# Masking the probabilities with one GpSimd select per step instead of adding a mask to the transposed scores on TensorE

**Profiler page.** How to read it: one execution, slowest core, us unless ns; L and a number is a source line. 1 busy time by engine, 2 the same in 40 slices (tenths; PEclk the granted TensorE clock), 3 DMA queues, 4 the chain that set the end, 5 groups by cost and what they waited for, 6 DMA issues and landing times.

```text
span 376.8 us, 6131 instructions
## 1 busy us (share of the span) xinstructions
PE 362.8 (96%) x2267; PEld 281.0 (75%) x2288; DVE 221.3 (59%) x462; ACT 173.1 (46%) x313; POOL 87.4 (23%) x74
## 2 busy tenths in 40 slices
PE   7998999999999999999999999999999999999993
PEld 4886866677766766667777788888888888888882
DVE  3778676777447685753558755434533543456666
ACT  5567435566345756693443443224343432223332
POOL 9715320000011001594000132244443223000000
PEclk9999999999999999999999999999999999999997
DMA  7500000000000095000000052222012200001012
GB/s 260 201 0 0 2 4 6 0 5 2 5 0 5 0 312 198 6 3 3 2 0 0 2 169 86 83 83 81 26 60 83 83 0 0 2 0 50 36 56 83
DMA packets 8921, 18.82 MB, mean 50 GB/s; under 512 B 960, under 2 KB 2240, under 8 KB 8896
## 3 DMA queue, kind: packets, MB, share of 16 engines
q1 hardware_dynamic: 7328, 15.34, 11.7%
q10 hardware_dynamic: 1568, 3.15, 2.5%
HBM read 16.12 MB, written 2.10 MB: 48 GB/s over the span
## 4 chain that ended last, share of the span: by engine, by line
PE 90%; DVE 4%; DMA 2%; ACT 1%; issue 1%; SPq 1%; DVEq 0%
PE bank L385 80%; PE bank L434 5%; PE bank L523 3%; DMA wqkv_raw<-w_qkv 1%; DMA QT<-max_rows 1%; PE bank L542 1%; PE bank L568 1%; DVE qkv_rows L903 1%; SPq L271 1%; PE bank L479 0%; DVE stats L1091 0%; DVE y L1089 0%; DVE neg_max L925 0%; DVE mag L1037 0%; DVE q_int L1086 0%
## 5 line engine op out<-in xcount | busy, mean ns | idle before, releaser
L385 PE MATMUL bank<-x1T_hi,gate_up_hi 128*128 128x512 f32 x176 | 68.7, 390 | 0.6 <-issue 0.6
L385 PE MATMUL bank<-x1T_hi,gate_up_lo 128*128 128x512 f32 x176 | 68.5, 389 | 0.0
L385 PE MATMUL bank<-x1T_lo,gate_up_hi 128*128 128x512 f32 x176 | 68.5, 389 | 0.0
L751 ACT ACTIVATE probs<-bank 128x512 f32<-128x512 f32 x96 | 50.4, 598 | 38.7 <-PE bank L385 38.6
L1048 DVE TENSOR_TENSOR val<-silu_g,bank 128x512 f32<-128x512 f32 x22 | 15.1, 687 | 60.1 <-PE bank L385 58.1
L385 PE MATMUL bank<-QT,KT 128*128 128x256 f32 (+1 forms) x128 | 44.4, 419 | 0.5 <-DMA QT<-max_rows 0.5
L933 DVE TENSOR_REDUCE neg_max<-bank 128x2 f32<-128x512 f32 x64 | 40.9, 678 | 2.3 <-PE bank L385 2.3
L364 POOL TENSOR_TENSOR gate_up_lo<-gate_up_raw,gate_up_hi 128x1024 fp32r<-128x1024 f32 x11 | 27.2, 2482 | 63.2 <-ACT gate_up_hi L762 63.2
L833 ACT ACTIVATE sign<-val 128x512 bf16<-128x512 f32 x22 | 13.9, 631 | 60.2 <-DVE val L1048 60.2
L385 PE MATMUL bank<-KT,QT 128*128 128x512 f32 (+1 forms) x128 | 39.6, 409 | 1.3 <-DVE qkv_rows L903 1.3
L385 PEld LDWEIGHTS bank<-x1T_hi,gate_up_hi 128*128 128x128 f32 x176 | 33.0, 188 | 7.6 <-issue 1.0
(11 more groups left out here) (109 smaller groups left out, 641.6 us busy)
## 6 DMA issues: line engine op xcount, KB each, us to landing
gate_up_raw<-w_gate_up SPq DMA_DIRECT2D x11, 512.0 KB, 3.5
w_down_raw<-w_down SPq DMA_DIRECT2D x11, 256.0 KB, 3.8
x<-x_tok ACTq DMA_DIRECT2D x1, 2048.0 KB, 12.5
out<-y SPq DMA_DIRECT2D x8, 256.0 KB, 2.0
wqkv_raw<-w_qkv SPq DMA_DIRECT2D x4, 384.0 KB, 5.0
xT_raw<-xT SPq DMA_DIRECT2D x1, 1024.0 KB, 4.9
wo_raw<-w_o ACTq DMA_DIRECT2D x1, 1024.0 KB, 5.2
xT_raw<-xT SPq DMA_DIRECT2D x4, 128.0 KB, 5.1
```

Of the source, the lines that this page charges most:

```text
L385: return nc.tensor.matmul(out, lhsT, rhs, start=start, stop=stop, skip_group_check=shared)
L751: nc.scalar.activation(dst, src, ACT.Exp, scale=SCALE).then_inc(exp_done, 1)
```

**Starting point.**

- median of 3 runs: 379.08 us (379.03 to 380.14)
- span of the profiled execution: 376.8 us
- TensorE busy: 362.8 us (96%)
- TensorE weight loads busy: 281.0 us (75%)
- VectorE busy: 221.3 us (59%)
- ScalarE busy: 173.1 us (46%)
- GpSimd busy: 87.4 us (23%), 74 instructions
- chain that ended last: TensorE 90%, VectorE 4%, DMA 2%
- matmuls with `early_queries`, 128x256 and 128x512 bf16: 93 recorded, 24.4 us busy, first at 53.4 us, last at 189.7 us

**Computes.**

```python
scores = jnp.einsum('bhqd,bhkd->bhqk', q, k) * scale
mask = jnp.triu(jnp.full((t, t), -jnp.inf, dtype=scores.dtype), k=1)
scores = scores + mask
attn = jax.nn.softmax(scores, axis=-1)
out = jnp.einsum('bhqk,bhkd->bhqd', attn, v)
```

**Modification.** Each of the 32 steps loses three matmuls with `early_queries` (256, 256 and 512 columns), and the tile, its memset and its select at the start go. GpSimd sets to 0 the probabilities of keys later than the query, in blocks 0 and 1 of `probs` (128x1024 elements, float32), after the third exponential of the step; `pv` waits for that select in place of the exponentials. GpSimd's order is made anew: its low parts of stacks and weights and its additions to `x1` are laid into iterations behind the selects.

```diff
+            def select(e):
+                p = probs[:, e % 2, 0:2].rearrange("p b j q -> p (b j) q")
+                pool.wait_ge(exp_done, 3 * (e + 1))
+                nc.gpsimd.affine_select(out=p, in_=p, compare_op=ALU.is_ge, fill=0.0, base=0,
+                                        pattern=[[0, 2 * REP], [1, P]], channel_multiplier=-1).then_inc(masked, 1)
-            for tt in range(TT):
+            for tt in range(TTH):
                 stack_lo(tt)
...
-            for c in range(C):
-                pool.wait_ge(wo_hi, c + 1)
-                nc.gpsimd.tensor_tensor(wol[:, c, :], wo_raw[:, c, :], woh[:, c, :].bitcast(F32),
-                                        ALU.subtract).then_inc(wo_lo, 1)
...
+            for i in range(STEPS + LAG2):
+                if i >= LAG2:
+                    select(i - LAG2)
+                if i in qkv_behind:
+                    stack_lo(qkv_behind[i])
+                if WO_AT[0] + 1 <= i <= WO_AT[0] + C:
+                    c = i - WO_AT[0] - 1
+                    pool.wait_ge(wo_hi, c + 1)
+                    nc.gpsimd.tensor_tensor(wol[:, c, :], wo_raw[:, c, :], woh[:, c, :].bitcast(F32),
+                                            ALU.subtract).then_inc(wo_lo, 1)
+                if i >= STEPS + LAG2 - TT:
+                    tt = i - (STEPS + LAG2 - TT)
...
+                    nc.gpsimd.tensor_tensor(x1[:, tt, :], x1[:, tt, :], bo_rows[:, :], ALU.add).then_inc(x_bo, 1)
...
-                    mm(bank[3 + a][:, :], KT[:, a, g, bh * T:bh * T + P], q, True, False, True)
-                    mm(bank[3 + a][:, :].rearrange("p (h c q) -> p h c q", h=2, c=2)[:, :, 0, :], identity_bf[:, :],
-                       early_queries[:, 0:2, :], False, True, True).then_inc(st_done, 1)
+                    mm(bank[3 + a][:, :], KT[:, a, g, bh * T:bh * T + P], q, True, True, True).then_inc(st_done, 1)
                 if s:
                     pe.wait_ge(exp_done, 3 * s)
-                mm(bank[5][:, :], identity_bf[:, :], early_queries[:, :, :].rearrange("p h q -> p (h q)"), True, False, True)
                 for a in range(2):
-                    last = mm(bank[5][:, a * T:(a + 1) * T], KT[:, a, g, bh * T + P:bh * T + T], q[:, :, P:T], False, a == 1, True)
+                    last = mm(bank[5][:, a * T:(a + 1) * T], KT[:, a, g, bh * T + P:bh * T + T], q[:, :, P:T], True, True, True)
                 last.then_inc(st_done, 1)
 
             def pv(s):
 
                 b, g, bh = at(s)
-                pe.wait_ge(exp_done, 3 * (s + 1))
+                pe.wait_ge(masked, s + 1)
```

More of the change, by code:

```diff
@@ L80, in layer @@
         later_keys = keep("later_keys", [P, REP, P], BF16)
-        early_queries = keep("early_queries", [P, REP, P], BF16)
         bo_rows = keep("bo_rows", [P, D], F32)
@@ L164, in layer @@
         max_t, max_hi, max_lo = sem("max_t"), sem("max_hi"), sem("max_lo")
-        st_done, exp_done, pv_done = sem("st_done"), sem("exp_done"), sem("pv_done")
+        st_done, exp_done, masked, pv_done = sem("st_done"), sem("exp_done"), sem("masked"), sem("pv_done")
         o_out, o_t, sum_inv, o_norm = sem("o_out"), sem("o_t"), sem("sum_inv"), sem("o_norm")
@@ L310, in _ @@
             nc.gpsimd.memset(later_keys[:, :, :], 0.0).then_inc(zeroed, 1)
-            nc.gpsimd.memset(early_queries[:, :, :], 0.0).then_inc(zeroed, 1)
-            pool.wait_ge(zeroed, 4)
+            pool.wait_ge(zeroed, 3)
             for m in (identity, identity_bf):
@@ L315, in _ @@
                                         pattern=[[-1, P]], channel_multiplier=1).then_inc(consts, 1)
[L316 to L319, removed]
+            nc.gpsimd.affine_select(out=later_keys[:, :, :], in_=later_keys[:, :, :], compare_op=ALU.is_ge, fill=MASKED,
+                                    base=0, pattern=[[0, REP], [-1, P]], channel_multiplier=1).then_inc(consts, 1)
             nc.gpsimd.memset(q_stack[:, :, :, EXTRA:W4], 0.0).then_inc(consts, 1)
@@ L325, in _ @@
             nc.gpsimd.memset(v_ones[:, :, :, HD:2 * HD], 1.0).then_inc(consts, 1)
+            pool.wait_ge(consts, 8)
+            nc.gpsimd.memset(KT[W4:P, 0, :, :].bitcast(F32), 0.0).then_inc(consts, 1)
             pool.wait_ge(consts, 9)
-            nc.gpsimd.memset(KT[W4:P, 0, :, :].bitcast(F32), 0.0).then_inc(consts, 1)
+            nc.gpsimd.memset(KT[0:W4, 1, :, :].bitcast(F32), 0.0).then_inc(consts, 1)
             pool.wait_ge(consts, 10)
-            nc.gpsimd.memset(KT[0:W4, 1, :, :].bitcast(F32), 0.0).then_inc(consts, 1)
-            pool.wait_ge(consts, 11)
             def stack_lo(tt):
@@ L350, in _ @@
                                                 ALU.subtract).then_inc(x2_lo, 1)
-            for c in range(C):
-                pool.wait_ge(wo_hi, c + 1)
-                nc.gpsimd.tensor_tensor(wol[:, c, :], wo_raw[:, c, :], woh[:, c, :].bitcast(F32),
-                                        ALU.subtract).then_inc(wo_lo, 1)
[L355 to L358, removed]
+            for i in range(STEPS + LAG2):
[10 more added lines that the diff above has]
+                    tt = i - (STEPS + LAG2 - TT)
+                    if tt == 0:
+                        pool.wait_ge(x1_in, 16)
+                        pool.wait_ge(bias_in, 32)
+                    nc.gpsimd.tensor_tensor(x1[:, tt, :], x1[:, tt, :], bo_rows[:, :], ALU.add).then_inc(x_bo, 1)
             def gate_up_lo(t, slot):
@@ L577, in _ @@
             qkv(2)
-            pe.wait_ge(consts, 11)
+            pe.wait_ge(consts, 10)
             pe.wait_ge(q_biased, 1)
@@ L716, in stack_hi @@
                 else:
-                    act.wait_ge(consts, 11)
+                    act.wait_ge(consts, 10)
                 act.wait_ge(q_biased, tt + 1)
@@ L914, in copy_stacks @@
                 if tt == 0:
-                    dve.wait_ge(consts, 11)
+                    dve.wait_ge(consts, 10)
                 for j in copied_by(tt)[1]:
```

**Estimate beforehand.** The prediction took TensorE to set the attention stage's pace, busy 26.47 of 27.00 us. From 379.1 us it took 14.4 us of matmuls and added 2.2 us for the maxima: about 367 us, stated as 367.2 us, range 364.0 to 371.5 us.

**Effect.** Run time went down by 2.5%.

The kernel after takes 369.60 us, median of 4 runs (369.01 to 370.32); the kernel before took 379.16 us beside it (379.03 to 380.14). The ratio is 0.9745 with a 95% interval of 0.9728 to 0.9762, so 9.6 us or 2.5% less. The prediction said 367.2 us with a range of 364.0 to 371.5 us. The profiled execution took 369.34 us, with a span of 367.6 us.

A forecast was written before the change was run, and what follows sets the result against it.

The forecast's parts named there:

- The gain for a step: In each attention step, removing the three mask matmuls saves TensorE 0.45 us, 14.4 us in 32 steps.
- the share by columns: In a step's transposed scores, 1,024 of 2,560 columns removed, which is 0.54 us of 1.35 us.
- The length of the select: On GpSimd in each step, the added select of 1,024 elements per partition takes 1.1 us, at 0.89 ns an element.
- After the attention nothing changes: Behind the attention stage, the kernel's time stays as it was; no cost charged there.
- so it is off the path: In a step, the 1.1 us select fits between the exponentials and the value matmuls, where some 2.2 us stay.
- the 2.2 us that the prediction reckoned: Room for the select between a step's last exponential and its value matmuls, with the 0.7 us wait taken off.
- The maxima's wait: Maxima travelling by DMA: shorter steps lengthen TensorE's 0.53 us wait by up to 0.9 us, two or three places, 2.2 us.
- All on the path: In the attention stage, the saving of all 32 steps, 14.4 us, counts in full.
- The feared slower end: In the 32 steps, a float32 select of 3.7 us makes GpSimd the pace, near 385 us; chance of slower 0.04.

**Why the prediction was right, and which terms were off.**

**Main cause.** The kernel is 9.6 us faster because TensorE, which paces the attention stage, no longer runs the 96 matmuls that added the mask. With these matmuls put back and the select kept the kernel took 380.15 us against 369.6 us. A plain step fell from 3.49 to 3.02 us: its transposed scores take 0.87 us in place of 1.35 us. For 32 steps that is 15.0 us.

**The gain for a step was right.** The prediction took 0.45 us, 14.4 us in all, a little below the share by columns (0.54 us). It measured 0.47 us.

**The length of the select was right.** It was taken as 1.1 us by a line through two selects of the setup (292 ns for 128 elements, 634 ns for 512), bf16 and float32 alike. It measured 1,092 ns for 1,024 float32 elements. That the data type matters little could be read before, at least for short selects: the setup's two selects of 128 elements, one bf16 and one float32, took 292 ns each.

**"After the attention nothing changes" and "so it is off the path" failed.** The select is off the path in every plain step: from the last exponential to the value matmuls there were 2.04 us, close to the 2.2 us that the prediction reckoned, and 0.9 us of them stayed free. But with the selects taken out the kernel took 367.6 us, 2.0 us less. The prediction compared the select only with the room in one plain step, and left out what the new work does to the rest of GpSimd's queue:

- At the end of attention GpSimd's low parts of the first two weight tiles now start at 183.52 us, behind all selects, 5.0 us before the last output transposes; in the kernel before they started at 169.05 us, 29.9 us before them. There they hit VectorE's normalisations, which took 2.13 and 2.18 us in place of 0.55 us, and everything behind them on VectorE came late: 1.2 us. With these two instructions moved up the kernel took 368.0 us and the normalisations 0.55 and 0.54 us. This was the largest cost of the select.
- In iteration 32, which has no new scores and so is short, the select came behind an addition to x. The exponentials ended at 155.74 us and the select started at 156.32 us, and the value matmuls waited 0.63 us. Without the selects the iteration takes 2.75 us in place of 3.44 us. The timeline of the kernel after (start, us, engine, operation):

```profile
155.08 1.28 POOL L369 TENSOR_TENSOR x<-x,bo_rows 128x512 f32<-128x512 f32 x1
...
156.32 1.09 POOL L344 TENSOR_SCALAR_AFFINE_SELECT probs<-probs 128x1024 f32<-128x1024 f32 x1
...
157.47 0.86 PE L396 MATMUL bank<-probs,v_ones 128*32 128x256 f32 x16 [0.63 <-POOL probs L344]
```

- The first value matmuls, in short steps too, waited 0.48 us for the first select.

**The maxima's wait was named but mis-sized.** The prediction charged 2.2 us for two or three places where the maxima come by DMA too late. There was one, iteration 26: its wait grew from 0.53 to 1.54 us, and the two shorter steps ahead of it gave nothing, 1.0 us lost. Elsewhere two steps of 3.0 us are long enough. The reason is not the length of the round trip: with a 2 MB load moved behind the arrival the iteration took 3.02 us in place of 4.83 us, and the kernel 368.0 us. The sign to read was that this one wait stood in a stretch where the DMA share was 1.00 (142 to 146 us), while iteration 10, with the same two plain steps ahead, had no wait.

**Four steps gave nothing, which the prediction missed.** "All on the path" counted 32 steps. Iterations 14, 15, 22 and 23 take 6.07, 6.17, 6.06 and 6.17 us with or without the mask matmuls, 1.9 us not gained. Behind the transposes of the stacks, the next scores wait until VectorE and ScalarE have copied the last bank, and the transposed scores only fill that time. The timeline of the kernel after:

```profile
79.00 0.58 ACT L245 CAST KT<-bank 64x512 fp32r<-64x512 f32 x1
79.11 0.69 DVE L245 CAST KT<-bank 64x512 fp32r<-64x512 f32 x1
...
80.07 0.47 PE L396 MATMUL bank<-KT,QT 128*128 128x512 f32 x1 [0.45 <-DVE KT L245]
```

TensorE idles 0.45 us there, about what the removed matmuls had taken. With the mask matmuls put back TensorE had no such wait, and the iterations took 6.07, 6.17, 6.06 and 6.17 us again; no run changed the copies themselves.

**The sum.** 15.0 us, less 1.9 (four steps with copies), 1.0 (maxima), 0.9 (iteration 32: the 0.4 us by which it grew and the 0.47 us it should have gained; by the kernel without selects 0.7 us of this is the select's), 0.5 (first value matmuls) and 1.2 us (end of attention), is 9.5 us; the medians differ by 9.6 us and the spans of the two profiled executions by 9.2 us. The prediction's sum was 12.2 us (366.9 us; the forecast then said 367.2 us): the cost was 5.5 us, not 2.2 us. Its mechanism for the gain was right, but that the time came within 2.4 us of the forecast is in part luck: 4.5 us of cost were missing (four steps, iteration 32, first value matmuls, end of attention), and the maxima charged 1.2 us too high and the gain taken 0.6 us too low made up for some of it. The gain held the direction, the cost set the size. The feared slower end, a select that paces the steps at 3.7 us, was far away: GpSimd has 11.53 us of work in 24.54 us.

**What to carry to other kernels.**

Work taken off the engine that sets the pace is worth its time only in the steps where that engine waits for nothing else; count the steps in which it fills a wait for another engine, and count them as zero. Work given to an engine with idle time must be looked at as a queue: what stands behind it moves too, and the largest cost of the select here was not in waiting for it but in an old instruction that it pushed back, from 29.9 to 5.0 us before the end of attention and so into another engine's way. When a small transfer is late, look at the DMA share beside it before blaming its round trip, and move the large load.

**What the runs showed of the hardware that was not expected.**

- VectorE's normalisation (TENSOR_SCALAR, 128x512 float32, SBUF to SBUF) takes 0.54 us alone. When it started at 184.06 us, inside a GpSimd TENSOR_TENSOR of about 2.46 us that had begun at 183.52 us, it ended at 186.19 us, 0.2 us after that instruction; the next one ended at 188.72 us, 0.3 us after the second. GpSimd's two took 4.92 us together, as long as elsewhere (2,491 ns each). So VectorE did not share but waited to the end. With the mask matmuls put back beside the select the same pair took 1.77 and 2.18 us and ended in the same way. The Trainium skill, "SBUF — State Buffer", section "Who interferes with whom", says that the two engines share a port pair, that VectorE's instructions in a two-port mode need it whole, and that whoever comes second blocks until the first is done. This trace agrees on the blocking: 2.13 and 2.18 us in place of 0.55 and 0.54 us. That this normalisation runs in such a mode no run here shows.
- VectorE's reductions for the maxima, which read PSUM, were not slowed by the selects: the one at 92.17 us, during the select of 91.64 us, took 0.68 us, and the means of the two groups of reductions were 690 and 678 ns in the kernel before, 688 and 679 ns in the kernel after.
- After a wait of 1.77 us TensorE's granted clock stood at 0.59 and 0.56 from 138 to 142 us in the kernel without selects; a wait of 1.54 us, in the kernel after, left it at 1.00. Iterations 26 and 27 together took 1.75 us more. This is one execution, and what made the difference was not tried.
- Removing the three short bf16 matmuls of a step saved 0.48 us for 1,024 columns, so 0.47 ns a column. The 1,536 columns of float32 data that stay take 0.87 us, 0.57 ns a column. So the share by columns (0.54 us) was a little too high, as the prediction had allowed for with its 0.45 us.
